# Sixteen attention slots of a vision tower with routed experts: the loop over twelve of them written out

## The diff under test

The loop over three pairs of entries becomes a loop of the program that writes the kernel. The twelve slots are therefore written out for PE, ACT, DVE, POOL and SP, and the slot's number is a plain integer in them. The operations, their order, the buffers and the semaphores are the same; the loops of the expert stage stay.

```diff
             slot(Slot(0, 0, prev=False))
             slot(Slot(0, 1, done=True))
-            with eng.Fori(0, B // 2 - 1) as r:
+            for r in range(B // 2 - 1):
                 for k in (2, 3):
                     slot(Slot(r, k))
                 for k in (0, 1):
                     slot(Slot(r + 1, k))
             for k in (2, 3):
                 slot(Slot(B // 2 - 1, k, nxt=k < 3, done=True))
```

## What the kernel has to compute

```
h = x @ tokW + pe                                  # 8 x 1024 x 128
h = concat([cls_tok, h], axis=1)                   # 8 x 1025 x 128
h = h + attention_1(layernorm(h))                  # softmax(q k^T / 4) v, then the output projection
y = layernorm(h)
x1 = y + attention_2(layernorm(y) * g1 + c1)       # the second attention
x2 = layernorm(x1) * g2 + c2
gates, experts = top_k(softmax(x2 @ wr), 2)
h = h + x1 + sum over the two of gate * (gelu(x2 @ w1[e] + b1[e]) @ w2[e] + b2[e])
```

## Where the time went without the edit

| What | Value |
|---|---|
| median of 3 runs | 2462.65 us (2461.75 to 2462.87) |
| the profiled execution | 2467.48 us, span 2465.8 us |
| instructions in the profile | 57908 |
| PE busy | 2274.0 us (92%) |
| DVE busy | 1904.5 us (77%) |
| ACT busy | 1573.9 us (64%) |
| POOL busy | 826.8 us (34%) |
| instruction queues q8 and q14 | 2.28 MB and 0.95 MB, 0.4% and 0.1% of 16 transfer engines |

### Profiler output for the unedited kernel

One profiled execution on the slowest core, in us unless ns is written; L12 is line 12 of the kernel. 1 busy time (PEld: TensorE's weight loads), 2 busy tenths in 40 slices (PEclk: granted clock), 3 DMA queues, 4 the chain that ended last, 5 costly groups with the idle time before them and its releaser, 6 DMA issues. The chain is left out here.

```text
span 2465.8 us, 57908 instructions
## 1 busy us (share of the span) xinstructions
PE 2274.0 (92%) x18187; PEld 1270.3 (52%) x18187; DVE 1904.5 (77%) x3605; ACT 1573.9 (64%) x3213; POOL 826.8 (34%) x1142
## 2 busy tenths in 40 slices
PE   7999999999999999999999999999998599999992
PEld 3444444444443444444444444444444499999992
DVE  3888888898887888888788898988895355666565
ACT  2577777777777777777777777778775144344440
POOL 2133121243422041534020334421024355556552
PEclk8799999999999999999999999999999799999996
DMA  2253512222221212131212222221212144344446
GB/s 56 47 144 105 122 30 43 50 37 61 34 46 34 40 39 49 37 55 33 49 36 46 43 40 50 35 44 28 35 21 65 58 125 134 118 125 138 140 120 236
DMA packets 116543, 169.26 MB, mean 69 GB/s; under 512 B 32231, under 2 KB 68203, under 8 KB 116288
## 3 DMA queue, kind: packets, MB, share of 16 engines
q1 hardware_dynamic: 95488, 130.37, 24.0%
q0 software_dynamic: 20800, 35.67, 4.4%
HBM read 70.61 MB, written 60.04 MB: 53 GB/s over the span
## 5 line engine op out<-in xcount | busy, mean ns | idle before, releaser
L1122 DVE TENSOR_REDUCE mxu<-ps 128x1 f32<-128x1024 f32 x1024 | 1237.5, 1217 | 151.7 <-PE ps L601 141.7
L1050 ACT ACTIVATE pr<-ps 128x512 f32<-128x512 f32 x2048 | 1107.8, 594 | 315.8 <-PE ps L627 291.8
L627 PE MATMUL ps<-qst,kst 64*128 64x512 f32 x2048 | 785.5, 458 | 12.2 <-DVE kl L1211 6.4
L601 PE MATMUL ps<-kst,qst 64*128 64x512 f32 x2048 | 765.8, 453 | 31.3 <-DVE mxu L1122 22.6
L637 PE MATMUL psV<-pr,vt 128*32 128x256 f32 x8192 | 659.4, 394 | 0.0
L601 PEld LDWEIGHTS ps<-kst,qst 64*128 64x128 f32 x2048 | 311.9, 188 | 324.0 <-DVE mxu L1122 154.6
L627 PEld LDWEIGHTS ps<-qst,kst 64*128 64x128 f32 x2048 | 325.4, 186 | 45.5 <-ACT pr L1050 24.5
L637 PEld LDWEIGHTS psV<-pr,vt 128*32 128x32 f32 x8192 | 162.0, 108 | 344.8 <-issue 249.2
L1673 POOL TENSOR_TENSOR Ut<-vcb,Ut 128x128 f32<-128x128 f32 x128 | 53.1, 418 | 751.8 <-ACT Ut L948 751.5
L1790 POOL DMA_INDIRECT shares<-hb,oidx x256 | 257.1, 1004 | 83.5 <-issue 83.5
L919 PE MATMUL ps<-ctxT,pr 128*128 128x128 f32 x2048 | 240.7, 276 | 1.2 <-DMA ctxT<-in_w 1.0
(11 more groups left out here) (330 smaller groups left out, 2586.5 us busy)
## 6 DMA issues: line engine op xcount, KB each, us to landing
slots_in<-zero POOLq DMA_DIRECT2D x64, 264.0 KB, 3.6
N<-slots_in SPq DMA_DIRECT2D x64, 264.0 KB
qst<-qh SPq DMA_DIRECT2D x256, 64.0 KB
kst<-kh SPq DMA_DIRECT2D x256, 64.0 KB
nT<-in_w SPq DMA_DIRECT2D x64, 256.0 KB, 2.9
ctxT<-in_w SPq DMA_DIRECT2D x64, 256.0 KB
shares<-zero POOLq DMA_DIRECT2D x36, 256.0 KB
qst<-ql SPq DMA_DIRECT2D x128, 64.0 KB
```

The source lines that it names most:

```text
L601: pe_.matmul(ps[:, BANKS + 2 * (t % 2) + i, :], qst[half, p, c * P:(c + 1) * P], kst[half, p, 512 * i:512 * i + 512], start=True, stop=Tru ...
L627: pe_.matmul(ps[:, z.bank((t, i)), :], kst[half, p, c * P:(c + 1) * P], qst[half, p, 512 * i:512 * i + 512], start=True, stop=True).then_i ...
L1050: act.activation(pr[:, t % 4, 512 * i:512 * i + 512], ps[:, z.bank((t, i)), :], ACT.Exp, scale=SCALE).then_inc(s["exp"], 1)
L1122: dve.tensor_reduce(mxu[:, w, h, c, 0:1], ps[:, first:first + 2, :].rearrange("p b s -> p (b s)"), AX_X, ALU.max).then_inc(s["p1u"], 1)
```

## Forecast, written ahead of the run

The prediction took TensorE, busy over 90% of nearly every attention slice, to set the pace. Its sum was 2462.65 - 11.8 (jumps back) - 2.4 (register arithmetic) = 2448.5 us; the text given shows no range.

## On the chip

New time over old: 0.994, so faster.

The changed kernel takes 2449.34 us (median, 2447.09 to 2450.66) where the kernel before takes 2462.65 us (2461.75 to 2463.78): 13.3 us less, a ratio of 0.994 with a 95% interval of 0.9929 to 0.9952. The forecast was 2448.5 us.

The account below looks back on a forecast made before the run.

Parts of the forecast that it names:

- The loop's two jumps back cost 11.8 us in all: Attention loop, starts of slots 6 and 10: jumps back cost 6.3 and 5.5 us, and removing both saves 11.8 us.
- The excess is a wait of TensorE at the jump and a lower clock around it: At the jump back, TensorE's weight load waits 3.9 us for nothing; granted clock 0.80 there, 1.00 at the loop's exit.
- feared case: Written-out attention slots: code has to be fetched, with a wait in each of twelve slots, giving 2498 us.
- The register arithmetic costs 2.4 us: Attention loop: register arithmetic for semaphore targets, estimated at 0.2 us in each of twelve slots, 2.4 us saved in all.
- The added code costs nothing: Attention stage: only code is added, each engine executes as many operations; instruction queues take 0.5% of transfer engines' time.
- The expert stage is not touched: Expert stage: the change leaves it as it was, so no term for it enters the sum.

## Looking back

### Why the prediction was right

**The loop's two jumps back cost 11.8 us in all.** Right, and the main cause of the outcome. Each slot issues one product (the class token's) once near its beginning, which dates it; the forecast compared the two intervals between such markers that hold a jump (113.6 and 112.8 us) with one where the loop is left (107.3 us). With the slots written out but the register arithmetic kept, these two intervals took 107.4 and 107.3 us against 113.5 and 112.8 by the same count, 11.6 us less, and the kernel was 13.4 us faster (ratio 0.9943, interval 0.9926 to 0.996). The 13.3 us of the change itself is the same within the intervals.

**The excess is a wait of TensorE at the jump and a lower clock around it.** Right: TensorE stood 3.8 us at each jump without waiting for another engine and then worked at half clock for about 5 us behind the first and 4 us behind the second, and after the change the longest such wait there is 0.4 us and the granted clock is 1.00. The forecast did not say why TensorE waits; only its feared case speaks of code that has to be fetched. That it is the jump over a long body, and not jumps as such, is shown: with twelve short jumps over a few instructions the kernel was as fast as with none (ratio to the kernel before 0.9945), and the loop of the expert stage, with about 95 matmuls a trip where the attention loop has about 3730, turns 14 times in 200 us of the trace before without a wait of TensorE over 0.9 us. For the fetch itself as the reason speak the instruction queues (9 packets in the 10 us around the first jump, 1 in the same 10 us after the change, none in those 200 us). With a hint instruction in each trip and the same jumps and register arithmetic, DVE's wait of 3.3 us went, but TensorE still waited 1.9 and 2.5 us and the kernel gained only 4.5 us; that the hint acts on the fetch is not shown. So this part is supported and not closed.

**The register arithmetic costs 2.4 us.** Too small by the traces. The size was an estimate, 0.2 us in each of twelve slots. With the slots written out, keeping the registers cost 0.65 us in each of the six short slots of the former loop (about 107 us each, the other six take 121 us and more; 643.8 us with registers, 639.9 us without), 3.9 us in all, and 0.1 to 0.2 us in those long ones that can be compared. The forecast had seen the 0.7 us between a slot in the loop and the last one and had put most of it down to other work on GpSimd in the last slots; with plain numbers the slots of the former loop take 106.4 to 107.0 us and the last one 106.6, so that was not the reason. The timed runs can't tell 2.4 from 3.9.

**The added code costs nothing.** Right: the straight code ran without new waits at the starts of the slots, every short slot in 106.4 to 107.0 us, and the instruction queues moved less than before (2.62 MB against 3.23). The feared case, a fetch wait in each of twelve slots and 2498 us, did not come; the slots already outside the loop had spoken against it. At the places of the two jumps a slot now took 106.6 and 106.6 us, as long as the slots outside the loop took before (106.7 and 106.6).

**The expert stage is not touched.** Right: 15.8 of the 17.5 us between the two spans lie between the first and the last marker of the attention stage.

The forecast ended 0.8 us below the median. That close it is luck: single runs of the change spread over 3.6 us, the register term was too small by at least 1.5 us, and the trace it was read from is of an execution 4.8 us slower than the median. The two traces differ by 15.8 us in the attention stage, the timed runs by 13.3.

### What to carry to other kernels

Compare, in the trace of the kernel that you have, the same piece of work at a turn of the loop, at the loop's exit and outside it: the difference is the price of a turn before anything is built. A turn over a long body (four attention slots) cost about 6 us here, and a loop of three trips has two turns, so 12 us. Turns over a body of about 95 matmuls cost nothing that shows, so look at the waits at a turn before writing a loop out; where between the two lengths the cost sets in was not measured. Write the loop out for all engines: with TensorE alone the gain was 8.6 us, with all five 13.4.

### What was not expected of the hardware

- About a third of a jump's price comes after the wait. The wait was 3.8 us at both jumps and the intervals 6.2 and 5.5 us longer; behind the wait the granted clock of TensorE was 0.50.
- A hint instruction at the top of each trip (three on each engine) freed DVE from its wait (3.3 us to none) but shortened TensorE's only from 3.8 to 1.9 and 2.5 us.
- The granted clock also falls for short times without a jump, in both kernels. Before, it was 0.50 from 644 to 648 us, in an interval of 123.8 us; after, it was 0.50 some 10 us before slot 12's marker, in an interval of 123.7 us where others of its kind took 121.0 to 122.6; ahead of that, in 1424 to 1434 us, TensorE was busy for 7.5 of 10 us. What decides in which intervals the clock falls was not tried. The stretch of after, with the granted clock as the last number but two:

```profile
1437.00:1441.00 4.00, 4.00 (x25) 1.43 (x25) 1.82 (x4) 2.06 (x5) 3.09 (x4) 0.50 0.09 27
```
